# A decoder layer on eight cores: the first output bias moves from four TensorE products to an addition on GpSimd

## What was changed

The bias is loaded once, over all 128 partitions, into a buffer of its own (`b_o`), and GpSimd adds it to the four tiles of the residual after the last group of the first attention. The four products, the buffer of ones, the rounding and splitting of the bias on one row and three small DMAs go. GpSimd now splits two of the four tiles of `v1` before the additions and the other two between the layer norm's columns.

```diff
@@ sync engine
-            sp.dma_start(o_raw[0:1, :], d["a_bo"]).then_inc(bo_in, 16)
...
-            sp.wait_ge(zeros_ready, 1)
-            sp.dma_start(bias_ones[98:100, :].bitcast(F32), inv_sum[0:2, 0:P]).then_inc(ones_rows, 16)
...
-            sp.wait_ge(bo_hi, 1)
-            sp.dma_start(q_stack[98:99, 0, :].bitcast(F32), inv_sum[0:1, :]).then_inc(bo_rows_in, 16)
-            sp.wait_ge(bo_lo, 1)
-            sp.dma_start(q_stack[99:100, 0, :].bitcast(F32), o_raw[0:1, :]).then_inc(bo_rows_in, 16)
...
             max_rows(SELF, 2)
+            sp.dma_start(b_o[:, :], d["a_bo"]).then_inc(bo_in, 16)
@@ GpSimd
-            pool.memset(bias_ones[:, :].bitcast(F32), 0.0).then_inc(zeros_ready, 1)
...
-            pool.wait_ge(bo_hi, 1)
-            pool.tensor_tensor(o_raw[0:1, :].bitcast(F32R), o_raw[0:1, :], inv_sum[0:1, :],
-                               ALU.subtract).then_inc(bo_lo, 1)
 
             def between_self(g):
-                if g in (1, NGRP - 1):
-                    split_low("o0" if g == 1 else "v1")
+                if g == 1:
+                    split_low("o0")
+                if g == NGRP - 1:
+                    split_low("v1", 0, 2)
+                    for t in range(QT):
+                        pool.wait_ge(bo_in, 16)
+                        pool.wait_ge(res_in[t], 16)
+                        pool.tensor_tensor(res[:, t], res[:, t], b_o[:, :], ALU.add).then_inc(res_biased, 1)
 
             attention(SELF, between_self)
...
-            ln_scalars(SELF)
+            ln_scalars(SELF, range(2))
+            split_low("v1", 2, 3)
+            ln_scalars(SELF, range(2, QT))
+            split_low("v1", 3, KT)
             low_queries(0, KT)
@@ ScalarE
-            act.wait_ge(bo_in, 16)
-            act.wait_ge(ones_rows, 32)
-            act.activation(inv_sum[0:1, :].bitcast(F32R), o_raw[0:1, :], ACT.Identity).then_inc(bo_hi, 1)
@@ VectorE, add_output
                 if layer == SELF:
-                    dve.wait_ge(res_in[t], 16)
+                    dve.wait_ge(res_biased, t + 1)
@@ TensorE
-            def add_bias(t):
-
-                if t == 0:
-                    pe.wait_ge(bo_rows_in, 32)
-                    pe.wait_ge(ones_rows, 32)
-                pe.matmul(out_tile(SELF, t), bias_ones[96:100, :], q_stack[96:100, 0, :], start=False, stop=False)
...
                         out_products(layer, t, (group,))
-                        if group and layer == SELF:
-                            add_bias(t)
@@ host
+    d["a_bo"] = bass.AP(d["a_bo"].tensor, 0, [[0, P], [1, D]])
```

More of the change, by code:

```diff
@@ L180, in decoder @@
         ident_r = sb("ident_r", [P, P], F32R)
-        bias_ones = sb("bias_ones", [P, P], F32R)
+        b_o = sb("b_o", [P, D])
         neg_half, minus_one, eps = sb("neg_half", [P, 1]), sb("minus_one", [P, 1]), sb("eps", [P, 1])
@@ L218, in decoder @@
         b_v_in = sem("b_v_in")
-        bo_hi, bo_lo, bo_rows_in, zeros_ready = sem("bo_hi"), sem("bo_lo"), sem("bo_rows_in"), sem("zeros_ready")
+        res_biased = sem("res_biased")
         q_raw_in = [sem(f"q_raw_in{i}") for i in range(KT)]
@@ L702, in copy_out @@
                     act.wait_ge(o_scaled, q)
-                else:
-                    act.wait_ge(bo_rows_in, 32)
                 act.activation(o_raw[:, :], O_ACC[:, :], ACT.Copy).then_inc(o_copied, 1)
@@ L985, in take_sums @@
                 else:
-                    dve.wait_ge(bo_rows_in, 32)
+                    dve.wait_ge(ones_rows, 16)
                 dve.transpose(inv_sum[:, :], S_ACC[:, :]).then_inc(s_read, 1)
@@ L1520, in _ @@
             lead(SELF, 0, self_values)
-            pe.wait_ge(ones_rows, 32)
+            pe.wait_ge(ones_rows, 16)
             attention(SELF)
```

## The program it belongs to

```python
# L0_attn_ref, H = 16 heads of HD = 32
q, k, v = rope(x @ Wq + bq), rope(x @ Wk + bk), x @ Wv + bv
attn = softmax(qh @ kh.T / sqrt(HD))
out  = (attn @ vh) @ W0 + b0            # b0: the output bias, 512 numbers
# the layer
x = layernorm(x + L0_attn_ref(x, ...))
x = layernorm(x + L0_xattn_ref(x, ctx, ctx, ...))
x = layernorm(x + L0_ffn_ref(x, ...))
```

## Baseline

| | before |
|---|---|
| median of 2 runs | 250.92 us (250.66 to 251.18) |
| profiled execution, its own time | 248.85 us |
| its span, slowest core | 247.0 us (cores 246.2 to 247.0) |
| TensorE (PE) busy | 238.4 us, 97% |
| VectorE (DVE) busy | 185.5 us, 75% |
| ScalarE (ACT) busy | 145.3 us, 59% |
| GpSimd (POOL) busy | 139.4 us, 56% |
| PE's share of the chain that ended last | 89% |
| DMA's share of it | 4% |

### Profiler output for the unedited kernel

The page is one execution under the profiler, slowest core; times in us unless marked ns, Lnnn a source line. Parts: engine busy times, 40 slices in busy tenths (PEclk is TensorE's granted clock), DMA queues, the critical chain, the costliest instruction groups (busy, mean ns, idle before and its releaser), DMA issues.

```text
span 247.0 us, 3611 instructions; the slowest of 8 cores (246.2 to 247.0 us)
## 1 busy us (share of the span) xinstructions
PE 238.4 (97%) x1198; PEld 151.9 (61%) x1198; DVE 185.5 (75%) x261; ACT 145.3 (59%) x268; POOL 139.4 (56%) x153
## 2 busy tenths in 40 slices
PE   7999999999999989999999999999999999999991
PEld 7888888754444444437888888645444444468850
DVE  2569897987669989966845258978489898757864
ACT  4646543066769787771873342388578577715642
POOL 2079796229378970935690039029598905908263
PEclk9998889999999999999889999999999999999999
DMA  7898799165790050668246569773000000000004
GB/s 160 300 324 265 176 204 208 37 137 126 203 265 8 0 172 3 170 161 231 121 98 137 118 149 208 186 171 90 3 3 2 1 5 0 0 3 1 0 1 170
DMA packets 12122, 28.50 MB, mean 115 GB/s; under 512 B 4421, under 2 KB 4679, under 8 KB 11208
## 3 DMA queue, kind: packets, MB, share of 16 engines
q1 hardware_dynamic: 12104, 28.28, 43.7%
HBM read 14.44 MB, written 1.05 MB: 63 GB/s over the span
## 4 chain that ended last, share of the span: by engine, by line
PE 89%; DMA 4%; DVE 2%; SPq 1%; ACT 1%; issue 1%; POOL 0%; POOLq 0%
PE g L1285 18%; PE g L1461 15%; PE x L1342 13%; PE o_acc L1368 12%; PE g L1322 9%; PE x L1420 9%; PE s_acc L1384 6%; DMA prob<-a_wq 3%; DMA q_stack<-neg_rows 2%; PE x L1584 1%; PE x L1569 1%; PE x L1435 1%; PE x L1450 1%; PE x L1443 1%; PE g L1596 1%; SPq L385 1%
## 5 line engine op out<-in xcount | busy, mean ns | idle before, releaser
L965 DVE TENSOR_REDUCE neg_max<-x 128x2 f32<-128x1024 f32 x64 | 75.6, 1214 | 16.4 <-PE x L1342 16.4
L753 ACT ACTIVATE prob<-g 128x512 f32<-128x512 f32 x112 | 60.8, 595 | 23.9 <-PE g L1461 23.2
L1461 PE MATMUL g<-q_stack,k_stack 98*128 98x512 f32 x128 | 46.7, 437 | 1.0 <-DMA q_stack<-neg_rows 0.9
L1461 PEld LDWEIGHTS g<-q_stack,k_stack 98*128 98x128 f32 x128 | 21.5, 188 | 34.9 <-ACT prob L753 22.6
L1342 PE MATMUL x<-k_stack,q_stack 96*128 96x512 f32 x128 | 38.9, 405 | 0.0
L534 POOL TENSOR_TENSOR acc<-prob 128x512 f32<-128x512 f32 x16 | 21.0, 1340 | 23.6 <-PE s_acc L1384 11.9
L534 POOL TENSOR_TENSOR acc<-res,prob 128x512 f32<-128x512 f32 x16 | 21.9, 1398 | 21.8 <-PE s_acc L1384 12.6
L1368 PE MATMUL o_acc<-prob,values 128*32 128x512 f32 x224 | 29.8, 604 | 0.0
L1342 PEld LDWEIGHTS x<-k_stack,q_stack 96*128 96x128 f32 x128 | 23.4, 190 | 6.9 <-DVE neg_max L965 2.0
L1285 PE MATMUL g<-x_hi,w_hi 128*128 128x512 f32 x48 | 20.7, 431 | 0.1
L1285 PE MATMUL g<-x_lo,w_hi 128*128 128x512 f32 x48 | 20.1, 419 | 0.0
(11 more groups left out here) (187 smaller groups left out, 458.8 us busy)
## 6 DMA issues: line engine op xcount, KB each, us to landing
k_stack<-prob SPq DMA_DIRECT2D x42, 128.0 KB, 2.3
q_stack<-o_hi SPq DMA_DIRECT2D x16, 128.0 KB, 2.4
q_stack<-acc SPq DMA_DIRECT2D x14, 128.0 KB, 2.4
prob<-xT SPq DMA_DIRECT2D x4, 256.0 KB, 6.0
prob<-a_wq SPq DMA_DIRECT2D x4, 256.0 KB, 8.4
acc<-rotary SPq DMA_DIRECT2D x2, 512.0 KB, 9.2
res<-rotary SPq DMA_DIRECT2D x2, 512.0 KB, 10.7
raw<-a_wv SPq DMA_DIRECT2D x1, 1024.0 KB, 11.8
```

Source lines behind the costliest of these rows:

```text
L753: act.activation(p_tile(layer, n)[:, c], G[i % NG][:, :], ACT.Exp, scale=SCALE).then_inc(g_evac, 1)
L965: dve.reduce_max(neg_max[:, a % 2, col:col + 2], X[n % NX][:, :].rearrange("p (t k) -> p t k", t=2), AX.X, negate=True).then_inc(x_done, 1)
L1461: pe.matmul(g_bank(("score", layer, n, c))[:, :], k_stack[0:98, slot, P * kt:P * kt + P], q_stack[0:98, slot, :], start=True, stop=True).t ...
```

## Forecast, written ahead of the run

TensorE was taken to bound the kernel from 90 to 150 us. Bias products of 1.7 us, less a wait of about 0.9, left a gain of 0.8 to 1.7 us, taken as 1.1: 249.8 us, between 248.5 and 251.2.

## On the chip

About level: a run takes 0.46% less time than it did.

| | before | changed |
|---|---|---|
| median, measured in turn with each other | 250.04 us (35 runs) | 248.78 us (36 runs) |
| ratio, 95% interval | | 0.9954 (0.9937 to 0.9971) |
| profiled execution, its own time | 248.85 us | 249.21 us |
| its spans by core | 246.2 to 247.0 us | 243.4 to 247.4 us |

What follows compares the result with a forecast made beforehand.

Steps and rivals of the forecast that it cites:

- TensorE bounds the kernel there, the products hold 1.7 us: From 90 to 150 us the chain runs almost wholly through TensorE's products; four bias products of 0.42 us each go.
- GpSimd takes the additions in idle time: GpSimd's four additions, 1.37 us each, 5.5 us in all, fall mostly into idle time, without delaying the query weights' split.
- The additions stretch VectorE's last low part from 0.82 to 1.79 us, and TensorE waits 0.9 us: Last head group of the first attention: additions beside VectorE's low part add up to 1.0 us; TensorE may wait about 0.9.
- The slack of 0.5 us shrinks, and TensorE waits for the low part: Low part ended 0.5 us before its products at 115.74 us; the fourth bias product's removal leaves about 0.1 us slack.
- The prediction's own terms: Bias products' 1.7 us on TensorE less a wait of 0.9 or so; gain 0.8 to 1.7 us, taken as 1.1.

## Review

### Why the prediction was right in its total and wrong in one term of it

**The main cause.** The change makes the kernel about 1.2 us faster (ratio 0.9954, 0.9937 to 0.9971) because four products, 0.42 us each, leave TensorE where it sets the pace. With four products of zeros put back into the changed kernel the gain was gone (ratio to before 1.001); with the products alone left out of the kernel before it was all there (0.9943). What else the change did had no measurable part: with the zeros put back the spans, averaged over cores and runs, were 243.84 us, and 243.78 us before the change.

**"TensorE bounds the kernel there, the products hold 1.7 us": right.** From the last head group's first score to the second layer's first transposition the mean over cores fell from 34.3 to 32.8 us, and by 1.56 us where a chance wait for two small DMAs was removed from both kernels, by issuing a 1 MB load behind them.

**"GpSimd takes the additions in idle time": right.** They took 5.47 us for four, against 5.5 forecast. The query weights' split ended at 130.7 us and was wanted at 134.25. With the additions left out the mean of the cores' spans was only 0.1 us lower.

**"The additions stretch VectorE's last low part from 0.82 to 1.79 us, and TensorE waits 0.9 us": wrong.** The low part is the instruction with which VectorE writes `o_lo` of a head group, just ahead of TensorE's products with it. The last one took 0.82 to 0.83 us beside the additions and 0.75 us without them. The step that failed was to read 0.82 us as its time by itself and 1.79 us as its time beside GpSimd. GpSimd ran beside it both times: in the kernel before, GpSimd's split of `v1` ended at 114.70 us, and the last low part had started at 114.43. So the additions only took the place of a split that was there already. What lengthens the instruction is a wait, and its length depends on how far GpSimd's instruction has got. In the changed kernel the earlier low part starts at 108.36 us, 0.04 us after a GpSimd instruction of 1.29 us, and ends at 110.15 us, 0.54 us after that one's end. The last low part starts at 113.53 us, when the addition under way has only 0.27 us to go, and ends at 114.35 us, again 0.55 us after the addition's end. In every such meeting, on all cores of all eight profiles, the end came 0.54 to 0.56 us behind GpSimd's. The next addition then takes 1.72 us in place of 1.29: GpSimd waits in its turn. The Trainium skill, page "SBUF — State Buffer", section "Who interferes with whom", says that a VectorE instruction with two inputs in SBUF and a GpSimd instruction that reads SBUF exclude one another, and that issue order decides who blocks. The trace agrees with that rule. That the meeting was short is no chance of one run: the first meeting is there before and after the change and starts both engines from the same moment, and the second comes out alike on all eight cores. But the prediction had not worked it out.

**"The slack of 0.5 us shrinks, and TensorE waits for the low part": right in kind, wrong in size.** The forecast was a slack of about 0.1 us and, with the low part stretched, a wait of 0.9 us. The low part was not stretched, and TensorE waits all the same: the weight load now comes 0.06 us after the low part's end and has been idle for 0.38 us, and the twelve products of the last group take 2.97 us in place of 2.72. The slack had been counted to the products at 115.74 us. Their first weight load started at 115.35, only 0.1 us after the low part's end at 115.25, and a product of 0.42 us less used that up.

**What gave back the rest was not foreseen.** The prediction looked for the return at the last head group's products alone. The second layer's stacking of keys and queries, 21 DMA issues in one queue, was nearly in time before; without the products it took 15.0 to 15.3 us in place of 14.6 to 14.7, and 0.1 to 0.2 us return ahead of the second layer's scores. Up to 0.3 us more return in its attention; where in it was not isolated. The prediction's own terms, taken in full, give 1.7 less 0.9, a gain of 0.8 us; it took 1.1 us from the range of 0.8 to 1.7. That this came out near the measured 1.2 is in part luck: the small returns that it did not foresee happened to add up to about what it had taken off for a cause that was not there. The median of before had also been 250.92 us from two runs and was 250.04 from 35; the forecast difference held better than the forecast time.

### What to carry to other kernels

Work that a bounding engine is freed of is worth its place in the chain, here 0.42 us for a product of four rows as for one of two, less what the engines and queues close behind can't follow; look for these one stage further on than the change itself, the DMA issue queue among them. A long duration beside another engine's instruction can be a wait with a phase: compare start and end times with those of the other engine's instructions before carrying it over to a new place, and look whether the short duration was alone. Where single executions scatter by more than the effect, compare stages over all cores, and remove the chance wait from both kernels to see the rest.

### What the runs showed of the hardware

- Waits of TensorE of 1.7 us (core 3 of the changed kernel's profile), of 2.0 and of 1.5 us (two cores of the changed kernel on another chip) were each followed by 3.4 us at half the full clock, which lengthened the next stretch of scores from 11.1 to 12.6 or 12.7 us. Other waits of up to 1.5 us were not, but near the start one of 0.8 us, with a few short ones about it, was (core 6 of the changed kernel's profile). A short wait for a small DMA can so cost 1.5 us more than itself.
- Two small DMAs of row maxima, issued 3 us behind a 1 MB load, landed in 1.8 to 3.7 us. Issued ahead of the load they landed in 1.7 to 1.9 us and kept TensorE waiting 0.3 us at most, and the kernel before gained 0.5% by this swap alone (0.9952, 0.9920 to 0.9984).
- The granted clock stood at 0.81 for 15 to 23 us near the start and on most cores for 7 to 15 us where the first layer meets the second, in the two profiles that stand beside the result, and not at all in the profiles taken on the two chips of the experiments. The Trainium skill, page "TensorE: Matmul & The Clock Gate", section "Seeing it yourself", describes a 13/16 clock that a current limit sets when several cores of a die run dense products. The level agrees; that it lasts as long as the load does not, as here it ended while TensorE stayed busy.
